# Smaller units of projection work between the attention steps of a fused transformer layer

## The edit

The units of K and Q are halved to 256 columns and those of V to two 128-column matmuls; their order stays, and `side_work` spreads twice as many of them evenly over the same 256 steps, so that a step has two or three halves where it had one or two units.

```diff
@@ side_work
-        v = [("v", c, (j, h)) for j in range(4) for h in range(2)]
-        units += [("k", c, i) for i in range(DC)]
+        v = [("v", c, (j, h)) for j in range(4) for h in range(4)]
+        units += [("k", c, i) for i in range(2 * DC)]
         if order[c] < OCH:
-            units += v[:4] + [("q", c, i) for i in range(DC)] + v[4:]
+            units += v[:8] + [("q", c, i) for i in range(2 * DC)] + v[8:]
         else:
             units += v
@@ prog_tensor
+            def half_part(p, m, which, i):
+
+                c, o = i // 2, i % 2 * 256
+                return E.matmul(psK[:, o:o + 256], weights(p, which)[:, c * 128:(c + 1) * 128],
+                                chunk3(m)[:, c, o:o + 256], start=(i == 0), stop=(i == 2 * DC - 1))
+
@@ prepare
-                        mm = k_part(p, m, i)
-                        if i == DC - 1:
+                        mm = half_part(p, m, 1, i)
+                        if i == 2 * DC - 1:
                             mm.then_inc(t_k, 1)
                     elif kind == "q":
                         if i == 0:
                             E.wait_ge(v_k, gen_a(m, 1))
-                        mm = q_part(p, m, i, psK[:])
-                        if i == DC - 1:
+                        mm = half_part(p, m, 0, i)
+                        if i == 2 * DC - 1:
                             mm.then_inc(t_k, 1)
                     else:
                         j, h = i
                         if j == 0 and h == 0:
                             E.wait_ge(v_v, m)
-                        for cc in range(4 * h, 4 * h + 4):
+                        for cc in range(2 * h, 2 * h + 2):
                             mm = v_part(p, m, j, cc)
-                        if j == 3 and h == 1:
+                        if j == 3 and h == 3:
                             mm.then_inc(t_v, 1)
```

More of the change, by code:

```diff
@@ L1350, in prog_vector @@
                         m = NCH * (g // STEPS + 1) + k
-                        if kind == "k" and i == DC - 1:
+                        if kind == "k" and i == 2 * DC - 1:
                             evacuate_k(m)
-                        elif kind == "q" and i == DC - 1:
+                        elif kind == "q" and i == 2 * DC - 1:
                             evacuate_q(m)
-                        elif kind == "v" and i == (3, 1):
+                        elif kind == "v" and i == (3, 3):
                             evacuate_v(m)
```

## The program it belongs to

```python
x = L0_attn_x                       # (2, 8192, 1024)
xn = _layernorm(x, axis=-1)
# _L0_attn_ref(xn, ...), 16 heads of 64:
q = jnp.einsum('bsd,dhk->bshk', x, Wq) + bq
k = jnp.einsum('bsd,dhk->bshk', x, Wk) + bk
v = jnp.einsum('bsd,dhk->bshk', x, Wv) + bv
scores = jnp.einsum('bqhk,bshk->bhqs', q, k) * scale
attn = jax.nn.softmax(scores, axis=-1)
ctx = jnp.einsum('bhqs,bshk->bqhk', attn, v)
attn_out = jnp.einsum('bqhk,hkd->bqd', ctx, Wo) + bo
...
x = x + _L0_attn_ref(xn, ...) + _L0_ffn_ref(xn, ...)
```

## Baseline

| of the kernel before | |
|---|---|
| time, median of 3 runs | 3088.16 us (3075.64 to 3091.96) |
| profiled execution: its own span, slowest core | 3103.7 us (cores from 3040.7) |
| TensorE busy | 2893.8 us (93%) |
| ScalarE busy | 2180.8 us (70%) |
| mean granted TensorE clock, that core | 0.978 |
| chain that ended last | TensorE 76%, ScalarE 10% |
| 400 to 2150 us: ScalarE's exponentials | 1827, busy 1699.5 us, idle before them 47.2 us |
| the same: TensorE's scores wait for ScalarE | 25.2 us, 88 times |
| the same: TensorE's product with V waits for VectorE's copy of `psB` | 12.4 us, 24 times |

### One profiled run, no edit

The page is one execution under the profiler, slowest core; times in us unless marked ns, Lnnn a source line. Parts: engine busy times, 40 slices in busy tenths (PEclk is TensorE's granted clock), DMA queues, the critical chain, the costliest instruction groups (busy, mean ns, idle before and its releaser), DMA issues.

```text
span 3103.7 us, 90922 instructions; the slowest of 8 cores (3040.7 to 3103.7 us)
## 1 busy us (share of the span) xinstructions
PE 2893.8 (93%) x38146; PEld 1817.1 (59%) x38146; DVE 619.2 (20%) x1077; ACT 2180.8 (70%) x2446; POOL 476.5 (15%) x529
## 2 busy tenths in 40 slices
PE   5689999999999999999999998999799999999998
PEld 3455555555555555555555554444577777877786
DVE  6721111111111111111111111255311111111111
ACT  6789999999999999999999999998111111111111
POOL 1000000001001000010000001011233333333332
PEclk9799999999999999999999999999899999999999
DMA  9973326657656667676575564112366466367620
GB/s 277 289 213 129 137 69 134 159 133 160 147 133 158 154 147 139 145 156 134 129 151 110 132 151 151 35 70 70 112 194 188 75 162 195 64 165 197 194 43 3
DMA packets 136392, 434.84 MB, mean 140 GB/s; under 512 B 77056, under 2 KB 77264, under 8 KB 103744
## 3 DMA queue, kind: packets, MB, share of 16 engines
q0 software_dynamic: 67888, 264.64, 37.4%
q1 hardware_dynamic: 68112, 164.38, 17.7%
HBM read 852.55 MB, written 169.66 MB: 329 GB/s over the span
## 4 chain that ended last, share of the span: by engine, by line
PE 76%; ACT 10%; DMA 7%; issue 4%; DVE 3%; SPq 0%; DVEq 0%; POOLq 0%; ACTq 0%; POOL 0%
PE psB L763 20%; PE psA L745 18%; PE psA L888 16%; ACT pt L964 9%; PE psK L667 6%; PE psV L675 6%; DMA ring<-wsc,widx 5%; PE psB L906 4%; DMA xst<-x 2%; PE psK L906 2%; PE psV L906 2%; PE psK L671 2%; ACT xnTs L934 1%; DVE cx L1261 0%; DVE stats L1016 0%
## 5 line engine op out<-in xcount | busy, mean ns | idle before, releaser
L964 ACT ACTIVATE pt<-psA 128x1024 bf16<-128x1024 f32 x2048 | 1904.3, 1047 | 55.7 <-PE psA L745 49.1
L763 PEld LDWEIGHTS psB<-vx,pt 128*128 128x128 bf16 x16384 | 614.3, 98 | 502.2 <-issue 502.0
L763 PE MATMUL psB<-vx,pt 128*128 128x65 bf16 x16384 | 862.4, 195 | 31.0 <-issue 14.8
L745 PE MATMUL psA<-qt,kt 64*128 64x512 bf16 x4096 | 802.8, 387 | 30.3 <-ACT pt L964 25.5
L888 PE MATMUL psA<-xtb,ring 128*128 128x128 bf16 x9984 | 588.6, 222 | 53.1 <-DMA ring<-wsc,widx 40.0
L888 PEld LDWEIGHTS psA<-xtb,ring 128*128 128x128 bf16 x9984 | 579.2, 100 | 68.7 <-issue 59.3
L1001 ACT ACTIVATE silb<-psA 128x512 f32<-128x512 f32 x156 | 93.1, 597 | 529.0 <-PE psA L888 524.4
L745 PEld LDWEIGHTS psA<-qt,kt 64*128 64x128 bf16 x4096 | 202.2, 92 | 430.8 <-issue 343.5
L667 PE MATMUL psK<-xnTs,wqkv 128*128 128x512 bf16 x1024 | 372.4, 397 | 13.5 <-DVE kt L1026 8.1
L675 PE MATMUL psV<-wqkv,xnTs 128*128 128x128 bf16 x4096 | 365.6, 219 | 0.1
L586 POOL DMA_INDIRECT ring<-wsc,widx x234 | 233.8, 999 | 577.6 <-PE psA L888 351.4
(11 more groups left out here) (185 smaller groups left out, 1141.5 us busy)
## 6 DMA issues: line engine op xcount, KB each, us to landing
xnTs<-xnT SPq DMA_DIRECT2D x91, 1024.0 KB
wsc<-gate_up POOLq DMA_DIRECT2D x64, 1024.0 KB, 9.6
xst<-x SPq DMA_DIRECT2D x64, 512.0 KB, 14.1
wsc<-down POOLq DMA_DIRECT2D x32, 1024.0 KB, 9.4
xnT<-xnTs SPq DMA_DIRECT2D x16, 1024.0 KB, 11.1
xs<-zero POOLq DMA_DIRECT2D x13, 792.0 KB, 4.6
xre<-x SPq DMA_DIRECT2D x16, 512.0 KB
out<-outst POOLq DMA_DIRECT2D x16, 512.0 KB, 3.1
```

The source lines that it names most:

```text
L745: mm = E.matmul(psA[:, o:o + 512], kt[p % 2][hh * 64:hh * 64 + 64, kc * 128:(kc + 1) * 128], qt_[p % 2][hh * 64:hh * 64 + 64, qb * 512:(qb ...
L763: mm = E.matmul(psB[:, hh * 512 + j * 65:hh * 512 + j * 65 + 65], pt[:, po:po + 128], vx[p % 2][:, vo:vo + 65], start=(kc == 0 and j == 0) ...
L964: E.activation(pt[:, (g % 4) * 1024:(g % 4 + 1) * 1024], psA[:, (g % 2) * 1024:(g % 2 + 1) * 1024], AF.Exp, bias=EXP_BIAS, scale=0.125).th ...
```

## A guess before measuring

The prediction took ScalarE to set the attention steps' pace by 0.01 us a step. With extra loads hidden and 0.15 us gained in each of 28 blocks, 4 us in all, it forecast 3084 us, range 3068 to 3100.

## On the chip

The kernel needs nearly the same time, 0.42% more.

The change made the kernel slower by 0.42%: the ratio is 1.0042, with a 95% interval of 1.0022 to 1.0061. The medians of all 22 runs of each kernel are 3103.55 us after and 3081.61 us before.

What follows compares the result with a forecast made beforehand.

Steps and rivals of the forecast that it cites:

- Prices forecast rightly: Attention steps of the first seven head pairs: about 1.00 us with three halves, an average of 0.916 us again.
- who sets the pace: Attention steps, first seven head pairs: ScalarE at 0.926 us against TensorE's average 0.916, so ScalarE ahead by 0.01 us a step.
- the extra loads: 1,120 added K and Q matmuls with weight loads: two loads should hide, as V's four cost at most 0.02 us more.
- The gain that didn't come: Block ends: a shorter last step leaves TensorE about 0.1 us less late; 0.15 us a block, 4 us over 28 blocks.
- a second gap of 0.73 us: ScalarE idle in each block of 64 steps, some 25 steps after the block end, not looking like a long step.
- The way to the other side: 256-column halves don't hide loads: 0.02 us each, about 60 us, 3150 us in all; chance 0.11 of over 0.5% slower.

## Afterwards

### Why the kernel became slower, and the prediction missed

Forecast was a gain of 4 us; measured was a loss of 0.42%, some 13 us on the slowest core and 9 us in the mean over the cores. The main cause is the splitting of K and Q. It turns 1,120 matmuls of 512 columns into 2,240 of 256, each with a weight load of its own, on the engine that sets the pace of the attention steps. With the splitting alone, in the old order of work, the mean span over the cores rose by 7.0 ± 3.3 us; with the whole change by 9.0 ± 2.8 us; with quarters, three times as many extra pieces, by 24.7 ± 3.7 us (21.0 ± 2.9 us with the slightly lower clock of those executions taken out). With V's halves spread and not one matmul more it moved by -0.1 ± 3.2 us, and with as many extra instructions that do nothing by -0.4 ± 4.0 us.

**Prices forecast rightly.** The prediction put a step with two halves at about 0.89 us and one with three at about 1.00 us. They measured 0.893 to 0.898 and 1.003 to 1.010 us.

**The step that failed first: who sets the pace.** The prediction took ScalarE's pace as 36.10 us / 39 = 0.926 us a step, above TensorE's 0.916, and so took small additions to TensorE for free. Both numbers were misread. The 36.10 us hold 38 distances from start to start and the full 1.02 us of the last exponential, so the distance is about 35.08 / 38 = 0.923 us, and that was TensorE's pace seen through ScalarE: TensorE's step medians (the median distance from one pair of score matmuls to the next, for each kind of step) add to 1649.7 us over the 1,792 steps of the first seven pairs, 0.921 us a step. The row had no gaps because one exponential lasts 1.02 us or more, while over half of the starts in the kernel before are 0.904 us or less apart; such a row hides a wait of up to 0.1 us. Even in the last pair, where TensorE waits for every exponential, the distance is 0.917 us. In an ordinary step TensorE's 0.891 to 0.898 us are a little less than ScalarE's 0.904, but one step in eight takes 1.107 to 1.123 us, and over all of them TensorE is the slower one (0.921). So what was added to its steps was paid. An exponential cut by 0.05 us, to 960 of its 1,024 columns, bears this out: the medians of TensorE's steps stayed, and in the first seven pairs, where a ScalarE slower than TensorE by the predicted 0.01 us would have given 18 us, one trace shows 4 to 6 us. The whole gain was 10.7 ± 3.8 us with the clock taken out.

**The term sized wrongly: the extra loads.** "Two loads should hide" was drawn from V, whose four loads cost "at most 0.02 us more". They do cost 7 ns a unit (898 against 891 ns), and two pieces cost K and Q 2 ns in a short step and 5 ns in a long one. Over 1,792 steps that is 1654.0 - 1649.7 = 4.3 us, where the prediction had put 0.

The Trainium skill's page "TensorE: Matmul & The Clock Gate", section "Back-to-back issue gap", gives an isolated matmul of N columns N/2.4 + 2.5 ns, a fixed 2.5 ns for each piece; by that the 1,120 extra pieces would cost 2.8 us, an estimate from the page. The traces agree with the 2.5 ns a piece: 2 ns for one more (891 to 893), 5 ns for two more (1107 to 1112), 7 ns for three more (891 to 898). For a stream of weight loads and matmuls the same section gives about 81 ns at 128 columns and 131 ns at 512. There the traces differ, and the measurement decides: a second unit of 512 columns in a step added 216 ns (891 to 1107), and four pieces of 128 columns in the place of one of 512 added 7 ns.

**The gain that didn't come.** Forecast were 0.15 us a block, 4 us in all, from a shorter last step ahead of each block end. The gap there is 0.35 us before and after, and the step in which TensorE waits for the copy takes 0.53 us beyond its median in both kernels, about 15 us a core in all. The copy begins after TensorE's last product of the block, so the wait follows TensorE however early it comes there. The prediction also counted a second gap of 0.73 us in each block; the kernel before has blocks of 64 exponentials with no gap but the one at the end. That smoothing would free either engine didn't show: TensorE's waits for ScalarE over 1,400 us run from nothing to 15.0 us by core before the change, and from nothing to 10.9 us after it.

**The way to the other side** named in the prediction, halves that don't hide their loads, was the right mechanism with the wrong size: 0.02 us a half and 60 us in all were named, and 2 to 3 ns for each extra piece at the step, 6 to 8 ns in the whole time, were measured.

**What stays open.** The step medians explain 4.3 of the 9.0 us and 9.8 of the 24.7 us of the quarters. For the halves the measured attention steps of one trace, without the low clock, show some 5 us; the rest was not located, and 4.3 us is itself inside the interval of the splitting alone (7.0 ± 3.3 us). For the quarters the rest lies, in one trace, in longer or more frequent gaps outside the block ends (34 us a core at the full clock, against 23 before) and in a little more time at the low clock. That TensorE, with dearer steps, catches up more slowly after such a gap would fit; so would the longer program of the quarters, with 26 more instruction loads. No run isolates either, nor whether the price of a piece is that of the matmul or of its weight load.

### What to carry to other kernels

Before work is cut finer to smooth an engine's load, ask which engine sets the pace, and compare starts, not gaps: where an instruction lasts longer than the distance to the next one (1.02 us against 0.904 us here), a row without gaps says nothing about waiting. On the engine that sets the pace a smoother spread of the same work is worth nothing (-0.1 ± 3.2 us), and each further matmul with its load has a price (6 to 8 ns here), small as it looks in one step. Effects of a few tenths of a per cent are read from step medians and from the mean over all cores, with several executions: the attention steps of one trace, as they stand, showed no loss at all. And a wait read on one core is compared with the same wait on the others first: here it ran from nothing to 15.0 us within one execution.

### What the runs showed of the hardware

- Exponentials of 128x1024 that last 1.02 us or more start as little as 0.903 us apart, and of 128x960, lasting 0.97 us, 0.85 us apart.
- Extra instructions for TensorE that need no array were free within the interval: 2,240 fulfilled waits, with 9 more instruction loads of 16 KB (328 against 319), cost -0.4 ± 4.0 us.
- The long steps of TensorE outside the block ends (over 1.6 us) lie at the same places on most cores of one program: steps 551 and 686 on 7 of 8 cores in the changed kernel, 567, 671 and 941 on 7 of 8 in the kernel before. Of the changed kernel's 124 such steps, 101 have an instruction load that starts from 1.8 us before to 1.0 us after their start; of its quiet steps a third have. That is a coincidence in time, and no run shows it as the cause.
